# A mixture-of-experts kernel on one core: one shared step moved behind the rounds, the items' table moved from VectorE to GpSimd, the second expert matrix loaded later

## The chip, the core and the metric

The kernel runs on one core of a Trainium2 chip. The metric is the device time of one execution in microseconds (us), lower is better. The engines are TensorE (PE), VectorE (DVE), ScalarE (ACT), GpSimd (POOL) and SyncE (SP); SP, ACT and POOL also issue DMAs.

## What is computed

A conditioning step (a small product with a matrix chosen per sample) turns the input into T = 1024 tokens of D = 256 numbers, and the tokens go through a mixture of 16 experts, four to a token, with a shared part:

```python
xt = x.reshape(T, D)                                   # T = 1024, D = 256
probs = softmax(xt @ w_router)                         # E = 16 experts
top_w, top_i = top_k(probs, 4); top_w /= sum(top_w)
g = silu(einsum('td,edh->teh', xt, we1)) * einsum('td,edh->teh', xt, we3)   # H = 128
moe_out = einsum('teh,ehd->td', g * cw[:, :, None], we2)                    # cw: top_w of the chosen experts
shared = silu(xt @ ws1) * (xt @ ws3) @ ws2             # HS = 512
out = x + shared / 5 + moe_out * 4 / 5
```

## The kernel before, in words

**Shared part.** HS = 512 is cut into four units of 128, and the tokens into two halves of 512. One *shared step* `s` is one unit for one half: half `s % 2`, unit `s // 2`, steps 0 to 7. A step is `gate_up(s, 0)` and `gate_up(s, 1)` on PE (L892; six matmuls of 512 columns each, since the operands are split into a high and a low part), `shared_silu(s)` on ACT (L502), `gated(s)` on DVE (L618) and `down(s)` on PE (L904; eight matmuls of 256 columns). `STEPS` of the eight are done ahead of the rounds and the rest behind them.

**Routing.** DVE finds the four best experts of each token (L630 to L646). PE counts them per expert (`ranks`, L867), and DVE gives each of the 4096 (token, expert) results a slot, sorted by expert (L653 to L661). PE inverts that with one-hot matmuls (`choices`, L878), and DVE makes from it `token_i` (L709) and `back_i` (L712): which token stands in each slot and where its result goes.

**Items.** The slots make 32 tiles of 128. A tile that holds slots of two experts is worked on twice, so there are 47 *items* (tile, expert), two to a pair: 24 pairs. `item_bounds` (L670) and `item_rows` (L680), chains of small DVE instructions, compute the table of items; one matmul spreads it to all partitions (L887), and DVE writes from that the registers' tables and the masks (L720 to L724).

**Gathers and copies.** POOL gathers the rows of each tile with one indirect DMA (L445, 32 in all), once `token_done` is there. ACT copies tiles 0 to 3 into the ring `xt` (pairs 0 and 1, L536). From pair 2 on SP does it with one DMA a tile (`copy_pair`, L384), as soon as the tile has landed; `xt` has three places. On SP's queue stand, in this order: the loads of the shared and the experts' first matrices (L347), four loads of 512 KB of the experts' second matrix `w_2` (L365), then the copies from pair 2 on, with four more loads of matrices put behind some pairs (`LOAD_BEHIND`).

**Rounds.** Round `i` does on PE: the transposes of pair `i` (`turn_pair`, L950), the transposes of the gated rows of pair `i - 3` (L975), gate and up of pair `i - 1` (L991 for the first four pairs, which multiply once in plain float32; L997 after them, with high and low parts), and the product of pair `i - 3` with the second matrix (L1013). PE takes its instructions in the order in which they are written. DVE adds each item's result to `merged` (L791), and POOL scatters the merged tiles to `result` (L452).

**Behind the rounds.** The rest of the shared steps, then the results of each token are read back (L398) and weighted: for tiles 2 to 5 ACT multiplies them by the weights (`weigh`, L565) and DVE adds them up (`gather_pair`, L794); tiles 0 and 1 DVE does alone (L804), tiles 6 and 7 PE does with diagonal matrices (L1035). ACT's `weigh` is written behind all of its `shared_silu`:

```python
            for s in range(STEPS, LAST_STEP - 1):
                shared_silu(s)
            shared_silu(LAST_STEP - 1)
            for t in PAIR_TILES:
                weigh(t)
                weigh(t + 1)
```

Of the kernel before, what the change touches and what calls it, by code (L numbers as in the profile page):

```python
# [13 lines left out]
I32 = mybir.dt.int32  # L14
# [6 lines left out]
def adaln_ffn(nc, x, itok, cond_w, w_router, we1, we3, we2, ws1, ws3, ws2, out):  # L21
# [12 lines left out]
    STEPS = 2 * FRONT  # L34
    LAST_STEP = 2 * NSH
    UNITS = FRONT + E
    TK = TT * TOP_K
# [12 lines left out]
    LEAD = 6  # L50

    EARLY = 2

    LOAD_BEHIND = {8: UNITS - 2, 9: UNITS - 1, 11: UNITS, 13: UNITS + 1}
# [3 lines left out]
    ORDER = [0, 1, UNITS - LATE] + list(range(FRONT, UNITS - LATE)) + list(range(UNITS - LATE + 1, E + NSH))  # L58
    HI_ROWS = [15, 2, 3]
    HI_G = [[4, 5], [6, 7], [8, 9], []]  # L60
# [3 lines left out]
    SPLIT = {0: [9, 10], 1: [11, 12], 2: [13], 3: [14], 7: [16], 9: [17], 12: [18], 14: [19]}  # L64
    HI_BEHIND = {-1: [10], 0: [11, 12], 1: [13], 2: [14], 7: [16], 9: [17], 12: [18], 14: [19]}

    ZEROED = 4
    FREED = [T // P - 1, 2 * T // P]
# [8 lines left out]
    with ExitStack() as ctx:  # L77
# [50 lines left out]
        first_i = sb("first_i", [P, 1], I32)  # L128
# [14 lines left out]
        def early(first, tiles):  # L143
# [21 lines left out]
        span_i = later[:, 192:192 + 2 * E].bitcast(I32).rearrange("p (m e) -> p m e", e=E)  # L165
# [11 lines left out]
                  + [xt[:, FRONT, :, :].rearrange("p i d -> p (i d)")] + [raw[:, k, :] for k in range(4)])  # L177
# [7 lines left out]
        back_in = [w_lo[:, 2 * apart.index(t) + 2:2 * apart.index(t) + 4, :].rearrange("p e (k d) -> p (e k) d", d=D).bitcast(F32)  # L185
# [10 lines left out]
        item_ps = down_ps[1][1][:, 3 * TILES:3 * TILES + 4 * ITEMS_UP].rearrange("p (m n) -> p m n", m=4)  # L196
# [29 lines left out]
        route = sem("route")  # L226
        mask_done = sem("mask_done")
# [11 lines left out]
        w_in = [sem(f"w_in{n}") for n in range(E + NSH)]  # L239
# [51 lines left out]
        def shared_unit(u):  # L291
            return u if u < FRONT else UNITS + u - FRONT
# [36 lines left out]
        def _(sp):  # L329
# [5 lines left out]
            def load(n):  # L335
                if n < FRONT or n >= UNITS:
                    u = n if n < FRONT else n - UNITS + FRONT
                    sources = [w.rearrange("(p k) (s h) -> s p k h", k=KD, h=H)[u] for w in (ws1, ws3)]
                else:
                    sources = [w.rearrange("e (p k) h -> e p k h", k=KD)[n - FRONT] for w in (we1, we3)]  # L340

                if n >= UNITS - 2:
                    sp.wait_ge(t_gate_up, PLAIN)
                    sp.wait_ge(dve_lo, turn[n - (UNITS - 2) + FRONT] + 1)
# [16 lines left out]
            for n in range(2, UNITS - LATE):  # L361
                load(n)
            for q in range(4):
# [51 lines left out]
        def _(pool):  # L415
# [18 lines left out]

            pool.wait_ge(y_kept, 16)
# [22 lines left out]
        def _(act):  # L458
# [11 lines left out]
            def high(n):  # L470
# [3 lines left out]
                elif n >= E:  # L474
                    act.wait_ge(down_done, 2 * (n - E + 1))
# [103 lines left out]
        def _(dve):  # L579
# [38 lines left out]
            def gated(s):  # L618
# [3 lines left out]
                if s >= 2:  # L622

                    dve.wait_ge(down_done, 3 if s == 3 else s - 1)
# [31 lines left out]
            chain(dve.tensor_tensor(base_e[:, :], end_e[:, :], count, ALU.subtract))  # L656
# [13 lines left out]
            def item_bounds():  # L670

                chain(dve.tensor_copy(span_i[:, 0, :], base_e[:, :]))
                chain(dve.tensor_scalar(span_i[:, 1, :], end_e[:, :], float(P - 1), None, ALU.add))
                chain(dve.tensor_scalar(span_i[:, :, :], span_i[:, :, :], P.bit_length() - 1, None, ALU.logical_shift_right))
                chain(dve.tensor_tensor(spanned[:, :], span_i[:, 1, :], span_i[:, 0, :], ALU.subtract))
                chain(dve.scalar_tensor_tensor(out=sums[:, 1, :], in0=count, scalar=1.0, in1=spanned[:, :], op0=ALU.min, op1=ALU.mult))
                chain(dve.tensor_tensor_scan(end_i[:, :], ones_e[:, :], sums[:, 1, :], 0.0, ALU.mult, ALU.add))
                chain(dve.tensor_tensor(base_i[:, :], end_i[:, :], sums[:, 1, :], ALU.subtract))

            def item_rows():  # L680
                step(dve.tensor_scalar(ended[:, :], end_i[:, :], part[:, 0:1], None, ALU.is_le))
                chain(dve.tensor_scalar(begun[:, :], base_i[:, :], part[:, 0:1], None, ALU.is_le))
                step(dve.tensor_tensor(parts[:, 0:3, :], repeat(ended[:, :], 3), sums[:, :, :], ALU.mult))
                chain(dve.tensor_tensor(parts[:, 3, :], begun[:, :], count, ALU.mult))
                chain(dve.tensor_reduce(found[:, :], parts[:, :, :], AX.X, ALU.add))

                chain(dve.tensor_copy(first_i[:, :], found[:, 2:3]))
                chain(dve.tensor_scalar(first_i[:, :], first_i[:, :], P.bit_length() - 1, None, ALU.logical_shift_right))
                chain(dve.tensor_tensor(first_t[:, :], first_i[:, :], found[:, 1:2], ALU.subtract))
                chain(dve.tensor_scalar(first_t[:, :], first_t[:, :], part[:, 0:1], float(TILES - 1), ALU.add, ALU.min))  # L690
                step(dve.tensor_scalar(about[:, 0:1], found[:, 0:1], float(E - 1), None, ALU.min))
                step(dve.tensor_copy(about[:, 1:2], first_t[:, :]))
# [365 lines left out]
```

## Time and profile before

| | us |
|---|---|
| median of the runs shown (3) | 149.23 |
| lowest, highest | 148.73, 150.04 |
| the profiled execution, its own time | 149.68 |
| its span, first to last instruction | 147.8 |

The profile is of one execution. Busy times are per engine; matmuls are pipelined, and the ends of PE instructions are modelled. The chain of waits is followed back from the last instruction to what released it. In the timeline an "idle before" stands in square brackets with what ended it. A line "Lnnn" is a line of the kernel before, PEld is PE's weight load, and an engine's name with a q is its sequencer (SPq issues SP's DMAs).

### The profile page before, as it was taken

To read this page: it belongs to the slowest core of one execution; us is meant where nothing else is said; L and a number is where in the kernel's file an instruction comes from. 1 tells how busy PE (TensorE), PEld (TensorE's weight loads), DVE (VectorE), ACT (ScalarE), POOL (GpSimd) and SP (SyncE) were. 2 spreads that over 40 slices of the span, in tenths; PEclk is the share of its full clock that TensorE was granted. 3 is DMA by queue.
4 is the path that set the end of the run, shared out by engine and by line. 5 is a ranking of instruction groups with operands and counts; after the bars stand their busy time and mean duration, and the time that the engine had idled before them with its cause. 6 is when DMAs were issued, how large, how long until landed. Compare 5 with 4: busy or idle time off the path is not lost.

```text
span 147.8 us, 2807 instructions
## 1 busy us (share of the span) xinstructions
PE 137.1 (93%) x816; PEld 115.8 (78%) x816; DVE 102.6 (69%) x271; ACT 69.0 (47%) x158; POOL 66.6 (45%) x79
## 2 busy tenths in 40 slices
PE   5998999989898999997899999999999999999670
PEld 3338988868687778996799999999999978888560
DVE  1302875998848998873989998877577653157892
ACT  4003625999755553353444445468443431007910
POOL 0700000000777787774766785776577677100000
PEclk9999978999999999999999999999999999999998
DMA  2833898989934665678677765454442222399924
GB/s 43 281 68 83 238 282 261 351 250 300 351 108 133 201 212 157 200 203 254 216 238 213 233 229 197 159 216 177 174 151 108 106 100 95 90 379 412 379 75 142
DMA packets 23741, 29.81 MB, mean 202 GB/s; under 512 B 4112, under 2 KB 20496, under 8 KB 23600
## 3 DMA queue, kind: packets, MB, share of 16 engines
q1 hardware_dynamic: 19632, 19.86, 40.6%
q0 software_dynamic: 3120, 8.52, 17.9%
q10 hardware_dynamic: 976, 1.26, 2.7%
q8 instruction: 7, 0.11, 0.3%
q14 instruction: 6, 0.05, 0.1%
HBM read 17.58 MB, written 6.42 MB: 162 GB/s over the span
## 4 chain that ended last, share of the span: by engine, by line
PE 49%; DMA 22%; DVE 11%; POOL 6%; issue 5%; ACT 3%; SPq 1%; POOLq 1%; DVEq 1%; ACTq 0%
PE up_ps L997 15%; PE down_ps L1013 11%; PE gate_ps L950 5%; DMA store_t<-y_of,token_i 5%; POOL store_t L445 4%; DMA raw<-result 4%; DMA raw<-in_L_ffn_we 3%; PE down_ps L975 3%; PE down_ps L854 2%; PE up_ps L991 2%; ACT raw L567 2%; DMA itok_rows<-in_itok_B 2%; DMA g<-in_L_cond_weights,cond_idx 2%; DMA xt<-store_t 2%; PE down_ps L861 2%
## 5 line engine op out<-in xcount | busy, mean ns | idle before, releaser
L445 POOL DMA_INDIRECT store_t<-y_of,token_i x32 | 32.3, 1008 | 42.5 <-DVE token_i L709 29.7
L452 POOL DMA_INDIRECT result<-store_t,back_i x32 | 31.4, 980 | 12.9 <-DVE store_t L791 7.1
L791 DVE SCALAR_TENSOR_TENSOR store_t<-down_ps,valid,store_t 128x256 f32 x47 | 21.5, 458 | 8.5 <-DVE store_t L791 4.9
L1013 PE MATMUL down_ps<-w,gt 128*128 x94 | 24.4, 381 | 0.0
L997 PE MATMUL up_ps<-w_hi,x_hi 128*128 x78 | 23.6, 303 | 0.5 <-DVE x_lo L757 0.5
L997 PE MATMUL up_ps<-w_lo,x_hi 128*128 x78 | 22.0, 281 | 0.0
L997 PE MATMUL up_ps<-w_hi,x_lo 128*128 x78 | 21.9, 281 | 0.0
L547 ACT ACTIVATE gt<-down_ps 128x256 f32<-128x256 f32 (+1 forms) x24 | 9.1, 380 | 20.7 <-PE down_ps L975 20.6
L1013 PEld LDWEIGHTS down_ps<-w,gt 128*128 128x128 f32 x94 | 16.2, 190 | 1.9 <-issue 0.5
L555 ACT ACTIVATE sil<-up_ps 128x256 f32<-128x256 f32 (+1 forms) x24 | 9.1, 380 | 15.5 <-PE up_ps L997 11.6
L997 PEld LDWEIGHTS up_ps<-w_hi,x_hi 128*128 128x128 f32 x78 | 14.8, 189 | 0.7 <-issue 0.7
L950 PE MATMUL gate_ps<-ident,xt 128*128 128x128 f32 x94 | 14.4, 274 | 0.9 <-DMA xt<-store_t 0.8
L997 PEld LDWEIGHTS up_ps<-w_hi,x_lo 128*128 128x128 f32 x78 | 14.8, 190 | 0.0
L950 PEld LDWEIGHTS gate_ps<-ident,xt 128*128 128x128 f32 x94 | 11.5, 140 | 4.3 <-DMA xt<-store_t 2.1
L997 PEld LDWEIGHTS up_ps<-w_lo,x_hi 128*128 128x128 f32 x78 | 14.7, 189 | 0.0
L757 DVE TENSOR_TENSOR x_lo<-gate_ps,x_hi 128x512 fp32r<-128x512 f32 (+1 forms) x20 | 13.4, 672 | 1.3 <-ACT x_hi L551 0.8
L610 DVE TENSOR_TENSOR w_lo<-raw,w_hi 128x512 fp32r<-128x512 f32 x17 | 11.1, 689 | 2.3 <-ACT w_hi L476 2.0
L762 DVE TENSOR_TENSOR g<-sil,up_ps 128x256 f32<-128x256 f32 (+1 forms) x24 | 9.9, 411 | 3.0 <-ACT sil L555 2.8
L551 ACT ACTIVATE x_hi<-gate_ps 128x512 fp32r<-128x512 f32 (+1 forms) x20 | 11.6, 582 | 0.0
L625 DVE TENSOR_TENSOR g<-sil,up_ps 128x512 f32<-128x512 f32 x8 | 5.5, 685 | 8.9 <-PE up_ps L899 6.6
L836 PE MATMUL down_ps<-sil 128*128 128x512 f32 x16 | 9.6, 764 | 1.5 <-DVE sil L580 1.5
L476 ACT ACTIVATE w_hi<-raw 128x512 fp32r<-128x512 f32 x17 | 10.1, 622 | 1.8 <-DMA raw<-in_L_ffn_we 1.8
(153 smaller groups left out, 240.5 us busy)
## 6 DMA issues: line engine op xcount, KB each, us to landing
xt<-store_t SPq DMA_DIRECT2D x43, 128.0 KB
raw<-in_L_ffn_we SPq DMA_DIRECT2D x30, 128.0 KB, 3.3
w<-in_L_ffn_we SPq DMA_DIRECT2D x4, 512.0 KB, 6.3
w_lo<-result SPq DMA_DIRECT2D x4, 512.0 KB, 6.6
raw<-result SPq DMA_DIRECT2D x4, 512.0 KB, 7.0
acc<-in_x SPq DMA_DIRECT2D x2, 512.0 KB, 4.6
y_of<-store_t ACTq DMA_DIRECT2D x1, 1024.0 KB, 6.3
out<-acc SPq DMA_DIRECT2D x3, 256.0 KB, 2.1
```

The source lines that it names most:

```text
L445: pool.indirect_dma_start(xs[:, j, :], None, y_of, bass.IndirectOffsetOnAxis(ap=token_i[:, j:j + 1], axis=0),).then_inc(tile_in[j % TT], 16)
L452: pool.indirect_dma_start(result, bass.IndirectOffsetOnAxis(ap=back_i[:, j:j + 1], axis=0), merged[:, j, :], None,).then_inc(result_out[j ...
L476: act.activation(high_of(n), raw_at[n], ACT.Copy).then_inc(act_hi, 1)
L551: act.activation((x_hi[:, b, :, :] if n >= PLAIN else x_f[b])[:, 0:m, :], xt_ps[b][:, 0:m, :], ACT.Copy).then_inc(t_x_hi, 1)
L610: dve.tensor_tensor(low_of(n), raw_at[n], high_of(n).bitcast(F32), ALU.subtract).then_inc(dve_lo, 1)
L757: dve.tensor_tensor(x_lo[:, b, 0:m, :], xt_ps[b][:, 0:m, :], x_hi[:, b, 0:m, :].bitcast(F32), ALU.subtract).then_inc(t_x_lo, 1)
L762: dve.tensor_tensor(t_gated[:, b, 0:m, :], t_sil[:, b, 0:m, :], gu_ps[b][:, 0:m, H:2 * H], ALU.mult).then_inc(t_g, 1)
L791: dve.scalar_tensor_tensor(out=into, in0=out_ps[n % 2][:, h, :], scalar=valid[:, it:it + 1], in1=into, op0=ALU.mult, op1=ALU.add).then_inc ...
L836: pe.matmul(row_ps[0][:, :], warm[:, 0:P], warm, start=True, stop=True)
L950: last = pe.transpose(xt_ps[b][:, h, k * P:(k + 1) * P], xt[:, r, h, k * P:(k + 1) * P], ident[:, :])
L997: last = pe.matmul(gu_ps[b][:, h, :], (x_hi, x_lo)[a][:, b, h, k * P:(k + 1) * P], pair_of(w, experts[h], k), start=(m == 0), stop=(m == 3 ...
L1013: last = pe.matmul(out_ps[b][:, h, :], gt[:, b, h, :], w2_of(experts[2 + h]), start=True, stop=True)
```

## The change

Four edits.

1. `STEPS` goes from 4 to 3. Step 3 (unit 1, second half) is done behind the rounds with steps 4 to 7. Its matrices are loaded a second time (`AGAIN`, behind pair 14) and split again, since their place is used by an expert in between. `down` of step 3 waits until all items are merged.
2. [...] One scan stays on DVE, between its second and third group of `rows_hot`.
3. PE does the table's matmul straight behind `choices`.
4. SP issues the four `w_2` loads after the fourth gather has landed (`tile_in[3]`); PE waits for them at the first product with them and no longer at the first transposes.

The diff, cut to what matters:

```diff
-    STEPS = 2 * FRONT
+    STEPS = 2 * FRONT - 1
+    AGAIN = E + NSH
+    NEAREST = 1.5 * 2 ** 23
-    LOAD_BEHIND = {8: UNITS - 2, 9: UNITS - 1, 11: UNITS, 13: UNITS + 1}
+    LOAD_BEHIND = {8: UNITS - 2, 9: UNITS - 1, 11: UNITS, 13: UNITS + 1, 14: AGAIN}
...
@@ SP
             for n in range(2, UNITS - LATE):
                 load(n)
+
+            sp.wait_ge(tile_in[2 * EARLY - 1], 16)
             for q in range(4):
                 e = slice(q * E // 4, (q + 1) * E // 4)
                 sp.dma_start(w_2[:, e, :], we2[e].rearrange("e h d -> h e d")).then_inc(w_2_in, 16)
@@ POOL
+            def step(ins):
+                built[0] += 1
+                ins.then_inc(table, 1)
+            def chain(ins):
+                step(ins)
+                pool.wait_ge(table, built[0])
+            def whole_tiles(v):
+                chain(pool.tensor_scalar(v, v, -(P - 1) / 2, 1.0 / P, ALU.add, ALU.mult))
+                chain(pool.tensor_scalar(v, v, NEAREST, None, ALU.add))
+                chain(pool.tensor_scalar(v, v, -NEAREST, None, ALU.add))
+            def item_bounds():
+                step(pool.tensor_copy(span_f[:, 0, :], base_e[:, :]))
+                chain(pool.tensor_scalar(span_f[:, 1, :], end_e[:, :], float(P - 1), None, ALU.add))
+                whole_tiles(span_f[:, :, :])
...
+                pool.tensor_tensor(sums[:, 1, :], begun[:, :], spanned[:, :], ALU.mult).then_inc(spanned_done, 1)
+                pool.wait_ge(ended_done, 1)
+                chain(pool.tensor_tensor(base_i[:, :], end_i[:, :], sums[:, 1, :], ALU.subtract))
...
+            pool.wait_ge(counts_done, 1)
+            item_bounds()
+            item_rows()
             pool.wait_ge(y_kept, 16)
             pool.wait_ge(token_done, 1)
@@ DVE
             rows_hot(0)
             gated(0)
-            for c in range(1, TOP_K):
-                rows_hot(c)
+            rows_hot(1)
+            dve.wait_ge(spanned_done, 1)
+            dve.tensor_tensor_scan(end_i[:, :], ones_e[:, :], sums[:, 1, :], 0.0, ALU.mult, ALU.add).then_inc(ended_done, 1)
+            rows_hot(2)
+            rows_hot(3)
...
-            item_bounds()
-            item_rows()
-            gated(2)
             dve.wait_ge(items_out, 1)
...
-            low(LO_FRONT[0])
-            gated(3)
-            for n in LO_FRONT[1:]:
+            gated(2)
+            for n in LO_FRONT:
                 low(n)
@@ PE, ahead of the rounds
             gate_up(2, 0)
             choices()
+            item_rows()
             gate_up(2, 1)
-            gate_up(3, 0)
-            gate_up(3, 1)
-            item_rows()
+            pe.wait_ge(items_done, 4)
             down(1, [0])
+            pe.wait_ge(back_done, 1)
+            down(1, [1])
             down(2)
-            pe.wait_ge(back_done, 1)
-            pe.wait_ge(items_done, 4)
-            down(1, [1])
...
-            pe.wait_ge(w_2_in, 16 * 5)
             turn_pair(0)
-            down(3)
```

PE ahead of the rounds, from the last matmuls of `choices` to the first transposes. Before, both halves of the gate and up of step 3 stand ahead of the table's matmul (L889), and the table's matmul ahead of the products L912:

```order
L883 MATMUL down_ps<-store_t 128x96 x7
L899 MATMUL up_ps<-y_hi,w_hi 128x512 [waits g_done]
...
L899 MATMUL gate_ps<-y_hi,w_hi 128x512 [waits silu_done]
...
L899 MATMUL up_ps<-y_hi,w_hi 128x512 [waits g_done]
...
L889 MATMUL down_ps<-store_t 128x192 [waits item_table]
L912 MATMUL down_ps<-w,g 128x256 [waits g_done]
...
L912 MATMUL down_ps<-w,g 128x256 [waits g_done,items_done,back_done]
```

After (lines of the changed kernel: L917 is `choices`, L923 the table's matmul, L933 gate and up, L946 the products):

```order
L917 MATMUL down_ps<-store_t 128x96 x7
L923 MATMUL down_ps<-store_t 128x192 [waits item_table]
L933 MATMUL up_ps<-y_hi,w_hi 128x512 [waits g_done]
...
L946 MATMUL down_ps<-w,g 128x256 [waits g_done,items_done]
L946 MATMUL down_ps<-w,g 128x256
L946 MATMUL down_ps<-w,g 128x256 [waits g_done,back_done]
L946 MATMUL down_ps<-w,g 128x256
L946 MATMUL down_ps<-w,g 128x256 [waits g_done]
L946 MATMUL down_ps<-w,g 128x256 x3
```

Twelve matmuls of 512 columns are gone from here, and the matmul that waits for the table stands before the up half of step 2.

POOL after the change: 28 small instructions stand ahead of the first gather (here the first and last ones; L462 to L488 are the table, L507 the gathers):

```order
L440 AFFINE_SELECT store_t<-store_t 128x128
L462 COPY store_t<-base_e 128x16
L463 TENSOR_SCALAR store_t<-end_e 128x16
...
L487 TENSOR_SCALAR about<-found,first_t 128x2
L488 TENSOR_TENSOR store_t<-ident,about 48x192
L507 DMA store_t<-y_of,token_i 128x256 x32
```

Before, the gathers stood straight behind the constants.

ACT behind the rounds: before, four Silu stand ahead of the weighting of tile 2.

```order
L547 ACTIVATE gt<-down_ps 128x128 [waits t_g_turned]
L508 ACTIVATE sil<-gate_ps 128x512 [waits g_done,gate_done] x4
L567 ACTIVATE raw<-raw,top_w 128x256 [waits back2]
```

After, there are five:

```order
L609 ACTIVATE gt<-down_ps 128x128 [waits t_g_turned]
L570 ACTIVATE sil<-gate_ps 128x512 [waits g_done,gate_done] x5
L629 ACTIVATE raw<-raw,top_w 128x256 [waits back2]
```

The weighting comes one shared step later in ACT's order.

## Rows read from the trace of the kernel before

**Rows 1.** The profile page: busy time, share of the span, instructions by engine.
```profile
PE 137.1 (93%) x816; PEld 115.8 (78%) x816; DVE 102.6 (69%) x271; ACT 69.0 (47%) x158; POOL 66.6 (45%) x79
```

**Rows 2.** Busy time of each engine by stretch of the span.
```profile
core 0: us, PE busy (x) PEld busy (x) DVE busy (x) ACT busy (x) POOL busy (x), PEclk, DMA share, GB/s
...
44.60:52.40 7.80, 7.21 (x37) 5.52 (x35) 7.54 (x13) 3.68 (x8) 5.97 (x7) 1.00 0.59 166
52.40:121.40 69.00, 67.72 (x478) 62.47 (x479) 53.44 (x116) 32.75 (x82) 47.71 (x49) 1.00 0.57 187
121.40:139.00 17.60, 17.04 (x76) 13.98 (x74) 9.31 (x16) 6.93 (x16) 3.88 (x4) 1.00 0.69 264
```

**Rows 3.** The chain of waits, 36 to 53 us: start, length, what.
```profile
36.02 0.20 DVE token_i L709
36.27 0.75 issue
37.02 1.00 POOL store_t L445
...
40.83 0.95 POOL store_t L445
...
46.24 3.20 DMA store_t<-y_of,token_i
...
49.56 2.81 DMA xt<-store_t
...
52.41 0.66 PE gate_ps L950 x4
```

**Rows 4.** PE's timeline, 47 to 53 us: start, length, line, instruction.
```profile
47.87 1.89 PE L991 MATMUL up_ps<-raw,sil 128*128 x8
49.81 0.66 PE L950 MATMUL gate_ps<-ident,xt 128*128 128x128 f32 x4
50.32 1.99 PE L991 MATMUL up_ps<-raw,g 128*128 x8
```

**Rows 5.** The timeline behind the rounds: ACT and DVE.
```profile
129.12 0.60 ACT L508 ACTIVATE sil<-gate_ps 128x512 f32<-128x512 f32 x1 [3.91 <-PE gate_ps L899]
133.63 0.60 ACT L508 ACTIVATE sil<-gate_ps 128x512 f32<-128x512 f32 x1 [3.91 <-PE gate_ps L899]
134.45 6.50 ACT L567 ACTIVATE raw<-raw,top_w 128x256 f32<-128x256 f32 x16 [0.22 <-DMA raw<-result]
137.78 1.23 DVE L798 TENSOR_TENSOR raw<-raw 128x1024 f32<-128x1024 f32 x1 [0.24 <-ACT raw L567]
143.81 1.29 DVE L744 SCALAR_TENSOR_TENSOR acc<-down_ps,acc 128x512 f32<-128x512 f32 x2
```

**Rows 6.** The timeline: two early instructions of POOL, two places of DVE.
```profile
6.56 0.12 POOL L428 MEMSET ones_e<- 128x16 f32 x1
6.76 0.29 POOL L430 TENSOR_SCALAR_AFFINE_SELECT ident<-ident 128x128 f32<-128x128 f32 x1
...
25.26 0.17 DVE L656 TENSOR_TENSOR base_e<-end_e,sums 128x16 f32<-128x16 f32 x1
...
30.79 4.00 DVE L700 TENSOR_SCALAR store_t<-store_t 128x128 bf16<-128x128 bf16 x24
```

**Rows 7.** The `w_2` loads (issue ns; first, last start), landing; ACT's copy of tile 3.
```profile
L365 SPq DMA_DIRECT2D w<-in_L_ffn_we x4: 434/507/617, 32.2 to 33.8; - x4
...
DMA to landing us min/median/max: 4.5/6.3/7.6
...
43.64 0.42 ACT L536 ACTIVATE xt<-store_t 128x256 f32 x1 [0.40 <-DMA store_t<-y_of,token_i]
```

**Rows 8.** PE's waits from 53 to 121 us: line, releaser, us in total, times, longest.
```profile
PE gate_ps L950 <- DMA xt<-store_t: 0.8, 1, 0.8
PE up_ps L997 <- DVE x_lo L757: 0.5, 1, 0.5
```

**Rows 9.** The stretch of low PE clock, columns as in rows 2.
```profile
20.10:23.50 3.40, 3.40 (x10) 2.65 (x9) 3.10 (x21) 1.31 (x3) 0.00 (x0) 0.50 0.86 251
```

More of the change, by code:

```diff
@@ L226, in adaln_ffn @@
         route = sem("route")
+        counts_done = sem("counts_done")
+        table = sem("table")
+        spanned_done = sem("spanned_done")
+        ended_done = sem("ended_done")
         mask_done = sem("mask_done")
@@ L238, in adaln_ffn @@
         items_done = sem("items_done")
-        w_in = [sem(f"w_in{n}") for n in range(E + NSH)]
+        w_in = [sem(f"w_in{n}") for n in range(AGAIN + 1)]
         w_2_in = sem("w_2_in")
@@ L289, in low_of, with unit_of @@
             return w_lo[:, w_slot(n), :]
-        def shared_unit(u):
-            return u if u < FRONT else UNITS + u - FRONT
+        def unit_of(s):
+            u = s // 2
+            return AGAIN if s == STEPS else u if u < FRONT else UNITS + u - FRONT
         def w13(w, m, k):
@@ new lines, in item_rows @@
+            def item_rows():
+                step(pool.tensor_scalar(ended[:, :], end_i[:, :], part[:, 0:1], None, ALU.is_le))
+                chain(pool.tensor_scalar(begun[:, :], base_i[:, :], part[:, 0:1], None, ALU.is_le))
+                step(pool.tensor_tensor(parts[:, 0:3, :], repeat(ended[:, :], 3), sums[:, :, :], ALU.mult))
+                chain(pool.tensor_tensor(parts[:, 3, :], begun[:, :], count, ALU.mult))
+                for w in (E // 2, E // 4, E // 8):
+                    chain(pool.tensor_tensor(parts[:, :, 0:w], parts[:, :, 0:w], parts[:, :, w:2 * w], ALU.add))
+                chain(pool.tensor_tensor(spread(found[:, :], 1), parts[:, :, 0:1], parts[:, :, 1:2], ALU.add))
+                chain(pool.tensor_copy(first_t[:, :], found[:, 2:3]))
+                whole_tiles(first_t[:, :])
+                chain(pool.tensor_tensor(first_t[:, :], first_t[:, :], found[:, 1:2], ALU.subtract))
+                chain(pool.tensor_scalar(first_t[:, :], first_t[:, :], part[:, 0:1], float(TILES - 1), ALU.add, ALU.min))
+                step(pool.tensor_scalar(about[:, 0:1], found[:, 0:1], float(E - 1), None, ALU.min))
+                step(pool.tensor_copy(about[:, 1:2], first_t[:, :]))
+                chain(pool.tensor_scalar(first_t[:, :], first_t[:, :], -float(P), None, ALU.mult))
+                chain(pool.tensor_scalar(about[:, 2:4], found[:, 2:4], first_t[:, 0:1], None, ALU.add))
+                pool.tensor_tensor(spread_items, repeat(ident[0:ITEMS_UP, 0:ITEMS_UP], 4), spread(about[0:ITEMS_UP, :], ITEMS_UP),
+                                  ALU.mult).then_inc(item_table, 1)
@@ L655, in _ @@
             chain(dve.tensor_tensor_scan(end_e[:, :], ones_e[:, :], count, 0.0, ALU.mult, ALU.add))
-            chain(dve.tensor_tensor(base_e[:, :], end_e[:, :], count, ALU.subtract))
+            dve.tensor_tensor(base_e[:, :], end_e[:, :], count, ALU.subtract).then_inc(counts_done, 1)
+            dve.wait_ge(counts_done, 1)
             chain(dve.tensor_tensor(slot_te[:, :, :], repeat(base_e[:, :], TT), rank_v[:, 0:TT, :], ALU.add))
@@ L668, in _ @@
             chain(dve.tensor_copy(row_f[:, :], row_i[:, :]))
[L670 to L692, printed above, removed]
-                chain(dve.scalar_tensor_tensor(out=about[:, 2:4], in0=first_t[:, 0:1].to_broadcast((P, 2)), scalar=-float(P), in1=found[:, 2:4],
-                                               op0=ALU.mult, op1=ALU.add))
-                dve.tensor_tensor(spread_items, repeat(ident[0:ITEMS_UP, 0:ITEMS_UP], 4), spread(about[0:ITEMS_UP, :], ITEMS_UP),
-                                  ALU.mult).then_inc(item_table, 1)
             def rows_hot(c):
```

50 lines of the change are left out of this document (26 added, 24 removed).

## The prediction, made before the changed kernel was run

> **What bounds the kernel now.** I read the page first, then the busy time by stretch, then the chain of waits, then the timeline at the two ends. PE is busy for 93% of the span [rows 1], and in the stretch of the rounds it is busy for 67.72 of 69.00 us [rows 2]: there the time is PE's. Its only waits there are one of 0.8 and one of 0.5 us [rows 8]. The interesting places are the entry to the rounds and the stretch behind them.
>
> At the entry two limits meet. The chain of waits goes from `token_i` (ready at 36.22) over POOL's first gather at 37.02, through one gather every 1.27 us (the fourth is at 40.83, three behind the first), to the eighth gather at 46.24, which takes 3.20 to land, and SP's copy of it into `xt`, 2.81, to the transposes of pair 3 at 52.41 [rows 3]. PE's own timeline arrives at the same moment: gate and up of pair 0 from 47.87 to 49.76, transposes of pair 2 at 49.81, gate and up of pair 1 until 52.31 [rows 4]. So PE's work ahead of pair 3 and the supply of pair 3 end within 0.1 us of each other. Taking work from PE alone in front of pair 3 gains next to nothing: PE takes instructions in written order, and the transposes of pair 3 stand ahead of all that follows.
>
> Behind the rounds, ACT does its last Silu at 133.63 to 134.23 and begins to weight the results at 134.45, released by a DMA after 0.22 us of idle; DVE's additions begin at 137.78 when ACT has done the first two tiles, and run in one chain to 145.10 and the output [rows 5]. There, too, two limits meet: the results' round trip, and PE's shared steps, which feed ACT's last Silu.
>
> **The change part by part.** All sums are made against the profiled execution's own 149.68 us, which is 0.45 over the median of 149.23.
>
> *Step 3 behind the rounds: +4.29.* One shared step behind the rounds takes what lies between two Silu, 133.63 - 129.12 = 4.51 us, with PE full in it (17.04 of 17.60 busy) [rows 5, 2]. After the change five steps precede the weighting in ACT's order, not four, so the last Silu ends at 138.74 if the rounds end where they did. The results have landed by 134.45, so the 0.22 of idle goes and ACT begins 4.51 - 0.22 = 4.29 us later; DVE's chain of 7.3 us (137.78 to 145.10) and the output behind it move by the same amount. Nothing else stands in that chain: DVE's own tiles and its last `gated` would end some 2 us before ACT has weighted tiles 2 and 3, and PE's diagonals before DVE's last addition.
>
> *Step 3 gone from the front: 0.* PE loses about 4.5 us of work ahead of pair 1's transposes. By the above it then waits for pair 2 (transposes at 49.81) and pair 3 (52.41) [rows 3, 4]. What remains is whether these two arrive earlier or later.
>
> *The table on POOL: first gather 1.2 us later (bounds 0 and 4.2).* The trace has no such small POOL instruction behind another. Nearest rows: a 16-element memset and the instruction that waits for it start 0.20 apart, a 128-element one takes 0.29 and with the gap of 0.08 before it 0.37 [rows 6]. The eight in front of the scan run from 25.5 (`base_e` is there at 25.43) and are done, at either price, before DVE comes to the scan, about 32.3 (its second group of eight ends there: 30.79 + 8 x 0.167). The 20 behind it start at 32.5: at 0.20 they end at 36.5, at 0.37 at 39.9. I take 0.27, between the rows and nearer to the small one, since most have 16 elements or fewer: 37.9, and 0.3, what lies between gathers at that pace beside 0.95 to 1.00 of work [rows 3], gives a first gather at 38.2 in place of 37.02. `token_i` itself is hardly touched (one scan of 0.2 in DVE's row). PE waits for the table from about 36 to 37.9, but its front is then done by 43, and pair 2 comes ten us later: no cost. The upper bound lets each also wait for a DVE instruction (0.42 each, first gather at 41.2).
>
> The Trainium skill, SBUF — State Buffer, "Who interferes with whom", states that VectorE and GpSimd share one port pair that is an exclusive lock, taken by VectorE's fast copies and `tensor_scalar` and by its instructions with two SBUF inputs; the `rows_hot` group (24 in 4.00 us [rows 6]) would be of that kind. No row here has both engines in such instructions at once; by the rule the table would come near the upper bound, which is a rival below.
>
> *The `w_2` loads behind the fourth gather: pair 3 another 2.9 us later (bounds 0 and 3.5).* Tile 3 landed 2.8 us after its issue (40.83, ACT's copy at 43.64 was released by it [rows 7]). From then SP issues four loads of 512 KB, some 0.5 each. Before, they were issued at 32.2 to 33.8 and landed 4.5 to 7.6 us after their own issues, that is at 36.7 to 41.4, one behind the other, 9.2 us from the first issue to the last landing [rows 7]. The same from 43.7 ends at 52.9 (without counting the later first gather again). SP's copies of pair 2 are now issued behind these loads on the same queue. That loads on that queue land one after another is why I take it that the copies come last: 53.0, not 49.8. Pair 3's copies are there by then too, since the gathers have their own queue, and PE reaches pair 3's transposes after those of pair 2 and the gate and up of pair 1, 2.3 us of work [rows 4]: 55.3 in place of 52.41, +2.9. The lower bound is that the copies share the wires and come in time; the upper that the gathers slow the loads by their own 0.5 MB.
>
> *The rest: 0.* A second load of 256 KB, one more ACT split (0.62) and one more DVE split (0.69) fall into round 16, where DVE and ACT have slack (53.44 and 32.75 busy of 69.00 [rows 2]); without that cover at most 0.7. DVE's own table work stood beside PE's step 3, so its going gives nothing to the path.
>
> Sum: 149.68 + 4.29 + 1.2 + 2.9 - 1.3 = 156.8; against the median, 0.45 less, **156.4**.
>
> **The rivals.**
> - *Only the end gets longer.* The table is in time and the copies are not held: the rounds end where they did. 149.23 + 4.29 = 153.5. For it: the DMA engines are busy for only 0.59 of the stretch 44.6 to 52.4 [rows 2]. Against it: 2 MB more go into just that stretch, ahead of the copies.
> - *GpSimd is slow* (the lock, or 0.42 an instruction): first gather at 41.2, 3.0 later than taken: 156.4 + 3.0 = 159.4.
> - *PE's clock falls.* PE has little to do between about 47 and 54. In the trace it ran at 1.2 GHz, half, from 20.1 to 23.5 [rows 9], behind a stretch of 32-column matmuls, at 2.4 else. The same length at half speed inside the rounds costs 3.4 / 2 = 1.7: 158.1.
> - *No slower after all.* If PE's work were what holds pair 3, the rounds would start 4.5 us earlier with step 3 gone, and give back the 4.29 at the end: 149.23 + 4.29 - 4.5 = 149.0. It decides from where pair 3's copy lands before 48.1 (52.37 - 4.29). Against it: with every gather at 1.25 us the eighth starts at 45.8, and 2.8 + 2.8 for landing and copy gives 51.4 even with free wires.
>
> **How the numbers follow.** Chances: forecast 0.47, only the end 0.19, slow GpSimd 0.15, clock 0.13, no slower 0.04, something else 0.02. The range holds the first four with their bounds: from 153.0, the end alone with pair 3 half a microsecond early, to 160.0, slow GpSimd with some of the clock. A measurement of this kernel can tell about 1% from no change, here 1.5 us; all but the last two cases are over that: slower 0.94, the same 0.03, faster 0.03.
>
> **What would show it.** Right: the first gather at about 38.2; the `w_2` loads issued after 44 and landed near 54, the copies of pair 2 just behind them; PE with two idle stretches of together over 5 us between 36 and 54, and hardly any in the rounds; ACT's weighting released by its own last Silu and no longer by a DMA, four us or more after the results landed. Wrong: transposes of pair 3 at or before 52.4, a weighting that still waits for a DMA, or an item table on POOL that ends after 40.

## The result, and the profile after

The changed kernel takes **161.82 us** (median of 10 runs, 160.45 to 162.97); the kernel before, on the same chip, 148.57 (median of 10, 147.07 to 150.72). The ratio is **1.0866, 95% interval 1.0807 to 1.0925**: slower by 13.25 us. The forecast was 156.4 with a range of 153.0 to 160.0. The sign was right; the median lies 1.8 us above the range, and the fastest run 0.45. The ten runs of the changed kernel lie in two groups, 160.45 to 161.02 and 162.61 to 162.97, the profiled run belongs to the upper one, and ratios here leave out runs that were disturbed, which is why two of the kernels below have no interval.

The profiled run of the changed kernel took 163.19 us (span 161.4), 13.51 more than the 149.68 of the one before. Five points of the traces cut the difference into terms that can be set against those of the sum (times from the chain and the timelines shown below; the prediction's terms are written as it put them, 3.2 being pair 2 at 53.0 and not at 49.81):

| stretch | before | after | difference | predicted |
|---|---|---|---|---|
| start to first gather | 37.02 | 39.04 | +2.02 | +1.2 |
| first gather to transposes of pair 2 | 12.79 | 19.40 | **+6.61** | +3.2 |
| pair 2 to transposes of pair 3 | 2.60 | 4.53 | +1.93 | -0.3 |
| pair 3 to the end of the last merge | 70.18 | 69.00 | -1.18 | -1.3 |
| last merge to the end of the last addition | 22.51 | 26.70 | +4.19 | +4.29 |
| sum | | | +13.57 | +7.1 |

So the end and the rounds came out as worked out. The miss lies ahead of 63 us: 0.8 at the start, 3.4 ahead of pair 2, 2.2 ahead of pair 3. The last merge of the kernel before, for the last two rows (the other times of before are in [rows 3], [rows 4] and [rows 5]):

```profile
122.11 0.48 DVE L791 SCALAR_TENSOR_TENSOR store_t<-down_ps,valid,store_t 128x256 f32 x1 [0.24 <-DVE store_t L791]
```

The page of the changed kernel: busy time (it answers to [rows 1]), granted clock and bytes moved, in 40 slices of 4.04 us:

```profile
PE 140.6 (87%) x816; PEld 119.5 (74%) x816; DVE 100.3 (62%) x253; ACT 69.6 (43%) x159; POOL 73.9 (46%) x107
...
PEclk9999969999599655999999999999999999999997
...
GB/s 56 240 65 126 288 259 329 281 87 0 97 150 375 354 136 130 130 132 229 228 236 216 231 227 267 171 221 165 168 161 97 100 102 97 262 402 374 67 65 130
```

PE has as many matmuls as before and a share of 87% in place of 93. The slices 13 and 14 (48.4 to 56.5 us) now move 375 and 354 GB/s, and the clock falls from the second of them on.

Busy time by stretch, to be read against [rows 2] (same columns):

```profile
core 0: us, PE busy (x) PEld busy (x) DVE busy (x) ACT busy (x) POOL busy (x), PEclk, DMA share, GB/s
...
44.60:58.45 13.85, 4.62 (x25) 3.36 (x23) 8.03 (x14) 4.26 (x9) 7.66 (x8) 0.83 0.86 283
58.45:62.80 4.35, 4.35 (x13) 3.52 (x14) 0.00 (x0) 0.60 (x1) 1.89 (x2) 0.50 0.37 125
62.80:131.40 68.60, 68.60 (x482) 63.68 (x481) 52.08 (x112) 33.91 (x83) 45.27 (x47) 0.99 0.54 181
```

Ahead of pair 2 (44.60 to 58.45) PE is busy for 4.62 of 13.85 us while the DMA engines are busy for 0.86 of the time; before, PE was busy for 7.21 of 7.80 there and the DMA engines for 0.59. From 58.45 to 62.80 PE is full, but at 0.50 of its clock. In the rounds it is now full (68.60 of 68.60).

The chain of waits, to be read against [rows 3]:

```profile
32.27 0.11 DVE store_t L741
...
32.45 0.24 POOL store_t L469
...
38.30 0.50 POOL store_t L488
...
39.04 1.10 POOL store_t L507
...
45.44 4.86 DMA store_t<-y_of,token_i
...
50.41 7.98 DMA xt<-store_t
...
58.44 1.12 PE gate_ps L982 x4
59.56 3.41 PE up_ps L1021 x8
62.97 0.85 PE gate_ps L982 x4
```

Before, this chain ran over the eighth gather (3.20 to land) and pair 3's copy (2.81). Now it runs over the sixth gather (4.86) and a copy of pair 2 that takes 7.98. Pair 3 is no longer late by itself: it follows pair 2 after PE's gate and up of pair 1 (L1021).

PE's timeline there (before: [rows 4]) and its waits in the whole span (before: [rows 8]):

```profile
41.42 4.71 PE L946 MATMUL down_ps<-w,g 128*128 128x256 f32 x16
45.96 1.27 PE L982 MATMUL gate_ps<-ident,xt 128*128 128x128 f32 x8
...
58.44 1.12 PE L982 MATMUL gate_ps<-ident,xt 128*128 128x128 f32 x4 [8.79 <-DMA xt<-store_t]
```

```profile
PE gate_ps L982 <- DMA xt<-store_t: 8.8, 1, 8.8
PE down_ps L923 <- POOL store_t L488: 3.0, 1, 3.0
```

PE's front is done at 46.1, some 3 us later than the prediction's 43: the table came later, and behind the wait for it PE ran at 0.50 of its clock from 40.2 to 43.6. Pair 2 was not there before 58.4 either way, so this costs nothing here; PE spends what it gained in one wait of 8.79 us. No wait of 0.8 or 0.5 in the rounds is left.

Behind the rounds (before: [rows 5]), ACT and DVE:

```profile
147.54 0.60 ACT L570 ACTIVATE sil<-gate_ps 128x512 f32<-128x512 f32 x1 [3.92 <-PE gate_ps L933]
148.03 6.48 ACT L629 ACTIVATE raw<-raw,top_w 128x256 f32<-128x256 f32 x16
...
131.49 0.48 DVE L825 SCALAR_TENSOR_TENSOR store_t<-down_ps,valid,store_t 128x256 f32 x1 [0.24 <-DVE store_t L825]
...
157.38 1.29 DVE L778 SCALAR_TENSOR_TENSOR acc<-down_ps,acc 128x512 f32<-128x512 f32 x2
```

The weighting follows the last Silu without idle time and no longer waits for a DMA, as forecast.

### The profile page after: what moved, and what is told of

Same layout as the page of the kernel before. It is cut to its first block, busy times and chain, and to the rows that moved or that the text cites. A ratio compares the mean times of both kernels' runs of the same rounds, so it can differ in the third digit from the quotient of the medians.

```text
span 161.4 us, 2820 instructions
## 1 busy us (share of the span) xinstructions
PE 140.6 (87%) x816; PEld 119.5 (74%) x816; DVE 100.3 (62%) x253; ACT 69.6 (43%) x159; POOL 73.9 (46%) x107
## 4 chain that ended last, share of the span: by engine, by line
PE 65%; DMA 14%; DVE 9%; POOL 6%; issue 3%; DVEq 0%; ACTq 0%; SPq 0%; POOLq 0%
PE up_ps L1027 17%; PE down_ps L1044 13%; PE gate_ps L982 6%; DMA xt<-store_t 5%; PE gate_ps L933 4%; PE up_ps L933 4%; PE down_ps L946 4%; PE up_ps L1021 4%; PE down_ps L1005 3%; POOL store_t L507 3%; DMA store_t<-y_of,token_i 3%; PE down_ps L888 2%; DMA itok_rows<-in_itok_B 2%; PE down_ps L895 2%; DMA g<-in_L_cond_weights,cond_idx 2%
## 5 line engine op out<-in xcount | busy, mean ns | idle before, releaser
L507 POOL DMA_INDIRECT store_t<-y_of,token_i x32 | 30.9, 965 | 21.5 <-PE gate_ps L982 15.1
L982 PE MATMUL gate_ps<-ident,xt 128*128 128x128 f32 x94 | 15.2, 286 | 8.8 <-DMA xt<-store_t 8.8
L982 PEld LDWEIGHTS gate_ps<-ident,xt 128*128 128x128 f32 x94 | 12.3, 147 | 11.9 <-DMA xt<-store_t 9.2
L672 DVE TENSOR_TENSOR w_lo<-raw,w_hi 128x512 fp32r<-128x512 f32 x18 | 11.9, 695 | 0.4
L613 ACT ACTIVATE x_hi<-gate_ps 128x512 fp32r<-128x512 f32 (+1 forms) x20 | 11.6, 582 | 0.0
L570 ACT ACTIVATE sil<-gate_ps 128x512 f32<-128x512 f32 x8 | 4.8, 594 | 14.8 <-PE gate_ps L933 14.8
```

The source lines that it names most:

```text
L507: pool.indirect_dma_start(xs[:, j, :], None, y_of, bass.IndirectOffsetOnAxis(ap=token_i[:, j:j + 1], axis=0),).then_inc(tile_in[j % TT], 16)
L613: act.activation((x_hi[:, b, :, :] if n >= PLAIN else x_f[b])[:, 0:m, :], xt_ps[b][:, 0:m, :], ACT.Copy).then_inc(t_x_hi, 1)
L672: dve.tensor_tensor(low_of(n), raw_at[n], high_of(n).bitcast(F32), ALU.subtract).then_inc(dve_lo, 1)
L982: last = pe.transpose(xt_ps[b][:, h, k * P:(k + 1) * P], xt[:, r, h, k * P:(k + 1) * P], ident[:, :])
```

## The experiments

Three theories were open for the 6.61 us ahead of pair 2. In the expectations, A is that the late `w_2` loads hold the copies by their place ahead of them on SP's queue; C is that the bytes do it, whichever queue they are on, since loads, gathers and copies share the same DMA engines; B is that the table on POOL is the main cost. D is the rival of the step behind, that it costs nothing. For C speak the rows of the `w_2` loads in the changed kernel (issue, landing; before: [rows 7]) and of the gathers up to 62 us:

```profile
L373 SPq DMA_DIRECT2D w<-in_L_ffn_we x4: 379/510/1482, 45.7 to 48.2; - x4
...
DMA to landing us min/median/max: 4.2/6.7/9.6
```

```profile
L507 POOL DMA_INDIRECT store_t<-y_of,token_i x14: 941/946/1435, 39.0 to 61.6; - x14
...
DMA to landing us min/median/max: 2.7/4.9/7.1
```

The last load lands at about 48.2 + 9.6 = 57.8, 12.1 us after the first issue at 45.7; before it was 9.2. The gathers, on their own queue, take up to 7.1 us, 2.7 where no load is beside them.

**e1, `w_2` at its old place**, and the rest of the change as it is.

```diff
@@ SP, changed kernel
-            sp.wait_ge(tile_in[2 * EARLY - 1], 16)
```

> The changed kernel with the w_2 loads back at their old place (no wait for the fourth gather). Theory A (the loads stand in SP's ring ahead of the copies of pair 2 and hold them): copies of pair 2 land about 2.0 us later than before (the first gather's delay alone), transposes of pair 2 near 52, no half clock after 50; total 148.6 + 4.3 (end) + 2.0, less up to 1.3 given back in the rounds: 153.6 to 154.9. Rival B (the table on POOL is the main cost): still over 158.

Measured: 157.46, the median of 153.53, 155.46, 159.46 and 159.66. The first two lie beside the range expected of A; the other two lie over B's 158, left no trace, and what made them longer stays open. So the totals alone do not decide; the trace does. In the profiled run (155.46) the first gather is 2.7 us behind `token_i`, as in the changed kernel, but pair 2 follows 12.46 us later (51.73), not 19.40. PE's wait:

```profile
PE gate_ps L981 <- DMA xt<-store_t: 2.3, 2, 1.7
```

The 8.8 is 2.3, 1.7 of it for pair 2. The place of the `w_2` loads is the main cost ahead of the rounds, and the table isn't.

**e4, the kernel before with that one edit.**

```diff
@@ SP, kernel before
+            sp.wait_ge(tile_in[2 * EARLY - 1], 16)
             for q in range(4):
@@ PE
-            pe.wait_ge(w_2_in, 16 * 5)
             turn_pair(0)
...
+                        pe.wait_ge(w_2_in, 16 * 5)
```

> The kernel before with the w_2 loads behind the fourth gather, and nothing else of the change. Theory A: transposes of pair 2 near 56.4 in place of 49.8, half clock behind it, end of the kernel unchanged: 148.6 + 6.6 + 0 to 2 - 1.3 = 154 to 156. Rival B: not over 150.

Measured: 155.69 (153.28 to 156.37; no interval), against 148.64 for the kernel before beside it. Pair 2 comes 18.36 us behind the first gather, 5.6 later than before, though PE's front and the table are the old ones:

```profile
PE gate_ps L951 <- DMA xt<-store_t: 5.6, 1, 5.6
```

The edit alone makes the loss that the whole change shows there.

**e2, the loads on another queue.** ACT issues the `w_2` loads, behind its four copies, so that they don't stand ahead of SP's copies any more.

```diff
@@ changed kernel
@@ SP
-            sp.wait_ge(tile_in[2 * EARLY - 1], 16)
...
-                sp.dma_start(w_2[:, e, :], we2[e]...).then_inc(w_2_in, 16)
@@ ACT, behind its copies of tiles 0 to 3
...
+                act.dma_start(w_2[:, e, :], we2[e]...).then_inc(w_2_in, 16)
```

> The changed kernel with the w_2 loads issued at the same time, but from ACT's queue, behind ACT's copies of the first four tiles. Theory A (order in SP's ring): pair 2's copies no longer stand behind the loads; transposes of pair 2 near 54, total about 156 to 157. Rival C (the wires: 2 MB of loads beside eight gathers, whichever queue): transposes of pair 2 still near 58, total about 161.

Measured: 158.98, ratio 1.0736 (1.059 to 1.0882), between A and C; the interval reaches up to the changed kernel's 1.0866, so the trace has to decide. Its chain ahead of pair 2, and the `w_2` loads (issue, landing):

```profile
44.14 3.53 DMA store_t<-y_of,token_i
...
47.78 7.31 DMA xt<-store_t
...
55.14 1.01 PE gate_ps L980 x4
```

```profile
L596 ACTq DMA_DIRECT2D w<-in_L_ffn_we x4: 402/529/893, 44.8 to 46.4; - x4
...
DMA to landing us min/median/max: 4.5/7.4/11.6
```

From the first `w_2` issue (44.83) to pair 2 it takes 10.3 us; in the changed kernel 58.44 - 45.70 = 12.7. So the order on SP's queue is worth some 2 us (1.7 counted from the first gather). (Issuing the loads also makes ACT late with the Silu of pair 0, by 2.6 us for PE; PE's wait for pair 2's copy, 3.0, comes behind that and covers it.) But a copy of 128 KB on a queue without loads still takes 7.31 and not 2.81: the rest goes with the bytes beside it. The Trainium skill, DMA: Bandwidth & Descriptors, "Queues, rings and completion order", has each DMA engine take turns between the rings that have work for it. The trace agrees: on a ring of its own the copy lands at 55.09, ahead of the last load (46.4 + 11.6 = 58.0), where in the changed kernel it came 0.6 us behind it.

**e8, half the bytes.** e4 with two of the four loads at the old place; the other two stand ahead of the copies on SP's queue as in e4.

```diff
@@ SP, e4
-            sp.wait_ge(tile_in[2 * EARLY - 1], 16)
             for q in range(4):
+                if q == 2:
+                    sp.wait_ge(tile_in[2 * EARLY - 1], 16)
```

> The kernel of e4 with two of the four w_2 loads at their old place, so that only 1 MB comes behind the fourth gather. Theory C (all that moves then shares the wires, so the hold goes by the bytes): from the first gather to the transposes of pair 2 about 15.5 us, between 12.8 before and 18.4 in e4; total about 151.5. Rival A (the place in SP's ring, whatever the bytes): over 17, total as e4, 154 to 156.

Measured: 151.48, ratio 1.0204 (1.0061 to 1.0347); pair 2 comes 15.32 us behind the first gather. Without the edit it is 12.79, with all four loads 18.36: half the bytes cost 2.5 of 5.6. This alone does not part A from C, since with half the loads there is also less ahead of the copies on SP's queue. The chain of e8 does:

```profile
43.76 6.08 DMA store_t<-y_of,token_i
...
49.96 2.36 DMA xt<-store_t
```

The copy of pair 2, on the loads' queue, takes 2.36 here; what is late is the gather, on POOL's own queue, with 6.08; in the kernel before none of the gathers up to 60 us whose landing the trace has took more than 3.8. So in e8 it is the bytes that cost, and not the place ahead of the copies. The same stretch up to pair 2, first of e4, then of e8 (columns as in [rows 2]):

```profile
44.60:55.72 11.12, 5.05 (x28) 3.90 (x26) 10.12 (x17) 3.52 (x7) 6.98 (x7) 0.92 1.00 331
```

```profile
44.60:52.36 7.76, 4.74 (x25) 3.69 (x23) 7.48 (x13) 3.23 (x7) 5.93 (x7) 1.00 0.82 269
```

11.12 us x 331 GB/s = 3.68 MB in e4, and 7.76 x 269 = 2.09 MB in e8: 1 MB less is 1.6 MB less by the time pair 2 is in, 3.4 us less (3.0 counted from the first gather). The cost follows the bytes, so C holds, with some 2 us of A in the changed kernel by e2.

**e3, PE filled while it waits.** Is it the low clock that makes pair 2 to pair 3 take 4.53 us? 24 matmuls of 512 columns go ahead of pair 2's transposes; their products are used by nothing, and the output is the same.

```diff
@@ PE, changed kernel, ahead of turn_pair(2)
+                    pe.wait_ge(added, 2)
+                    for f in range(24):
+                        pe.matmul(down_ps[0][0][:, :], high_of(3)[:, 0:P], y_hi[:, 0, 0:HALF], start=True, stop=True)
```

> The changed kernel with 24 more matmuls of 512 columns on PE (results not used) while it waits for pair 2. If the half clock after the wait comes from PE's idle time: clock 1.0 in 54 to 64, transposes of pair 2 to those of pair 3 in 2.6 us and not 4.5, total 159.5 to 160. If the clock has no part in it: the same 161.8.

Measured: 161.7, ratio 1.0847 (1.0698 to 1.0995): no gain in the total. The stretch from 50 to 70 us, first of the changed kernel, then of e3:

```profile
50.00:70.00 20.00, 11.56 (x49) 10.02 (x50) 6.67 (x13) 4.60 (x11) 8.91 (x10) 0.74 0.62 207
```

```profile
50.00:70.00 20.00, 16.90 (x86) 14.08 (x86) 8.47 (x17) 6.00 (x14) 11.04 (x11) 1.00 0.75 253
```

The clock stays at 1.00, and by the chain pair 3 follows pair 2 after 2.73 us and not 4.53. Counted from `token_i` the end comes 2.3 us earlier than in the changed kernel's trace; but `token_i` itself, which lies ahead of the edit, was at 38.09 in this run and not at 36.31 (the last section has what goes with that), and the medians are equal, with an interval of 2.2 us to either side. So the low clock did cost about 2 us in the trace that was shown; how much of it stands in the median stays open.

**e6, the table on POOL alone**, in the kernel before. The table's matmul stays at its old place on PE, behind step 3; of the change's order on PE only the products behind it are taken over.

```diff
@@ POOL, kernel before
+            pool.wait_ge(counts_done, 1)
+            item_bounds()
+            item_rows()
             pool.wait_ge(y_kept, 16)
@@ DVE (and the scan between two groups of rows_hot, as in the change)
-            item_bounds()
-            item_rows()
@@ PE
             item_rows()
+            pe.wait_ge(items_done, 4)
             down(1, [0])
-            down(2)
             pe.wait_ge(back_done, 1)
-            pe.wait_ge(items_done, 4)
             down(1, [1])
+            down(2)
```

> The kernel before with the items' table on POOL, and nothing else of the change (four steps ahead, w_2 at its old place). Theory A: the first gather comes 1.9 us later (2.7 after token_i in place of 0.8), pair 3 about 1.9 later, of which up to 1.3 is given back in the rounds; total 149.2 to 150.5. Rival (POOL's work also slows DVE and choices): token_i itself later, total over 151.

Measured: 150.44, ratio 1.0099 (1.0045 to 1.0154), that is 1.6 us by the medians. In the trace the first gather comes 2.76 us behind `token_i`, before 0.81: 1.95 later. Pair 3 (56.74) comes 2.4 later than before, counted from `token_i`; but the rounds give 1.6 of it back (expected: up to 1.3), and the last addition is only 0.5 later. So between 0.5 and 1.6 of the 1.95 is paid. As the rival has it, `token_i` itself is late in this trace, at 38.14; but in e5, whose table is on DVE, it is at 37.82, so the table on POOL is not needed for that.

**e7, the scan earlier.** In the changed kernel POOL waits 2.81 us for the scan that DVE does behind `gated(0)` and a group of `rows_hot`.

```diff
@@ DVE, changed kernel
             rows_hot(0)
+            dve.wait_ge(spanned_done, 1)
+            dve.tensor_tensor_scan(end_i[:, :], ones_e[:, :], sums[:, 1, :], 0.0, ALU.mult, ALU.add).then_inc(ended_done, 1)
             gated(0)
             rows_hot(1)
```

(The two lines are gone from behind `rows_hot(1)`.)

> The changed kernel with DVE's scan for the table ahead of gated(0), so that POOL need not wait for it some 2.8 us. Theory A (the chain of 28 POOL instructions and its wait set the first gather): first gather about 1 us after token_i in place of 2.7, the rest moves with it; total 1.7 less than the changed kernel, near 159. Rival: the gathers' wires decide (12 us of loads, gathers and copies), so that little comes of it: within 0.5 of 160.9.

Measured: 158.98, ratio 1.0754 (1.0624 to 1.0883), as Theory A had it, though the interval reaches up to the changed kernel's 1.0866. In the trace the first gather is 1.12 us behind `token_i` (before 0.81), so the place of the scan made all but 0.3 us of the table's delay. The rows of POOL in the changed kernel, to be read against [rows 6]:

```profile
25.95 0.71 POOL L463 TENSOR_SCALAR store_t<-end_e 128x16 f32<-128x16 f32 x1
...
27.80 1.09 POOL L465 TENSOR_TENSOR store_t<-store_t 128x16 f32<-128x16 f32 x1
...
32.45 0.23 POOL L469 TENSOR_TENSOR store_t<-store_t,sums 128x16 f32<-128x16 f32 x1 [2.81 <-DVE store_t L741]
...
35.05 0.22 POOL L478 TENSOR_TENSOR found<-store_t 128x4 f32<-128x4 f32 x1
35.33 0.19 POOL L480 COPY first_t<-found 128x1 f32<-128x1 f32 x1
35.61 0.19 POOL L456 TENSOR_SCALAR first_t<-first_t 128x1 f32<-128x1 f32 x1
```

The 20 instructions behind the scan run from 32.45 to 38.80, 0.32 each. One on a single element per partition still starts 0.28 behind the last: 0.19 of work and 0.09 until it starts, waiting for its predecessor.

**e5, the step behind alone**, in the kernel before.

```diff
-    STEPS = 2 * FRONT
+    STEPS = 2 * FRONT - 1
+    AGAIN = E + NSH
...
@@ PE
-            gate_up(3, 0)
-            gate_up(3, 1)
...
-            down(3)
```

(And the second load and splits of its matrices, as in the change.)

> The kernel before with one shared step behind the rounds, and nothing else of the change (table on DVE, w_2 at its old place). Theory A: gathers and copies come when they came, so transposes of pair 2 near 49.8 and of pair 3 near 52.4; the end, from the last merge to DVE's last addition, is 26.7 in place of 22.5; total 148.6 + 4.2 = 152.8. Rival D (the rounds begin earlier by the step that is gone): 148.5.

Measured: 153.49, ratio 1.0311 (1.0197 to 1.0425). The last merge ends at 122.53 (before: 122.59), the last addition 26.70 us later (before: 22.51). Most of PE's time that is freed in front goes into a wait for the table:

```profile
PE down_ps L889 <- DVE store_t L697: 3.2, 1, 3.2
```

D, which expected 148.5, is refuted: the supply did not let the rounds begin a step earlier, and pair 3 comes 15.0 us behind the first gather, before 15.4. Whether the step brought the rounds nothing at all is less sure. `token_i` was at 37.82 in this trace, 1.6 later than before; counted from it the last merge ends 1.7 us earlier than before here, and at the same time in e9, whose front is the same kernel.

**e9, e5 with another order behind the rounds.** ACT weights tiles 2 and 3 ahead of its last Silu, and DVE combines and adds accordingly earlier.

```diff
@@ ACT, e5
-            shared_silu(LAST_STEP - 1)
-            for t in PAIR_TILES:
-                weigh(t)
-                weigh(t + 1)
+            weigh(2)
+            weigh(3)
+            shared_silu(LAST_STEP - 1)
+            weigh(4)
+            weigh(5)
@@ DVE
-            for s in range(STEPS, LAST_STEP - 1):
+            for s in range(STEPS, LAST_STEP - 2):
                 gated(s)
             for t in OWN_TILES:
                 combine(t)
+            gated(LAST_STEP - 2)
+            gather_pair(2)
             gated(LAST_STEP - 1)
...
-            gather_pair(2)
```

> The kernel of e5 with another order behind the rounds: ACT weights tiles 2 and 3 ahead of its last Silu, DVE combines its own tiles ahead of the last gated but one and adds up tiles 2 and 3 ahead of the last gated. Theory A (the 4.2 at the end come from the order on ACT and DVE, not from PE's work): last merge to last addition near 24, total near 150.1. Rival (PE's step itself is the end): 26.7 and 152.8 as in e5.

Measured: 152.02, ratio 1.0234 (1.0116 to 1.0352). The weighting starts at 134.77, where [rows 5] has 134.45, yet the last merge to the last addition takes 24.99 us:

```profile
134.77 3.31 ACT L569 ACTIVATE raw<-raw,top_w 128x256 f32<-128x256 f32 x8 [0.47 <-DMA raw<-result]
```

```profile
140.71 0.68 DVE L628 TENSOR_TENSOR g<-sil,up_ps 128x512 f32<-128x512 f32 x1
...
146.93 0.69 DVE L745 SCALAR_TENSOR_TENSOR acc<-down_ps,acc 128x512 f32<-128x512 f32 x1 [0.88 <-PE down_ps L1030]
```

In the trace 1.7 of the 4.2 us come back; by the medians it is 1.5, and the intervals of e5 and e9 overlap. Then the last addition waits for PE's last product: PE's own work behind the rounds is 4.5 us longer and becomes the limit. Some 0.5 of it is the new order's own: PE waited 0.54 for DVE's last `gated` (140.71), which now stands behind the addition of tiles 2 and 3. The expectation of 24 us and 150.1 took too much back.

**e10, all three costs taken back at once:** the changed kernel with `w_2` at its old place (e1), the scan early (e7) and e9's order behind the rounds; the diffs are those three.

> The changed kernel with w_2 at its old place, the scan ahead of gated(0) and the order of e9 behind the rounds. If the three terms are all that costs: first gather about 1.1 after token_i, transposes of pair 3 near where they were, last merge to last addition 25.0 in place of 22.5; total 148.6 + 0.3 + 2.5 = 151.4. If something else in the change costs (the fifth split, the wait of PE for the table): over 153.

Measured: 151.38, ratio 1.0166 (1.002 to 1.0311). What is left is mostly the end: last merge to last addition 24.55 us, 2.0 over before. One thing came otherwise than expected: pair 3 is at 54.26, 16.8 us behind the first gather and not 15.4; the rounds give that back (last merge at 122.91, before 122.59). Nothing else in the change costs much, and no version here beats the kernel before.

The parts alone against the kernel before beside them: 4.6 us (e5), 1.6 (e6), 7.0 (e4; 5.8 by its trace). Their sum of 12.0 to 13.2 is nearly the 13.25 of the whole change.

## Why the prediction was right or wrong

- *The sign, and the end (+4.29): right.* +4.19 in the trace, the same 26.70 us in e5.
- *Step 3 gone from the front, 0: right as far as is shown.* e5 moves the last merge by 0.06 us; counted from `token_i` it gained 1.7 us in e5 and nothing in e9. The entry to the rounds was set by the supply of pairs 2 and 3 as much as by PE.
- *Given back in the rounds, -1.3: right,* -1.18, but in part by luck: the first microsecond of it was run at half clock. At full clock, in e3, the same stretch takes 68.4 us and not 69.0, so that more was given back than forecast.
- *The table on POOL, +1.2: too small by 0.8, within its bounds.* The start (32.5) was right; the step that failed is the pace: "I take 0.27, between the rows and nearer to the small one". It was 0.32. Size hardly matters to such an instruction here: on one element it still starts 0.28 behind the one it waits for. The rival of a slow POOL came in part, at 39.04 and not at 41.2. For the lock between DVE and POOL that it named speaks little: beside `rows_hot`, the eight instructions from 32.45 to 35.05 start 0.325 apart, and the eleven smaller ones behind them, to 38.30, 0.295. That is at most 0.25 us in all. In e7, where more of them run beside `rows_hot` (29.40 to 33.53), the same nineteen take 6.23 us (28.97 to 35.20) in place of 5.85. The Trainium skill (SBUF — State Buffer, "Who interferes with whom") lets one of the two engines block the other for a whole instruction; these traces show some tenths of a microsecond of it.
- *The `w_2` loads behind the fourth gather, pair 2 at 53.0 and pair 3 +2.9: this step failed.* The mechanism was the forecast one (the copies came behind the last load); the size was half of what came. Two sentences of the step were wrong. First, "The same from 43.7 ends at 52.9": the length of 9.2 us was taken over from a place in which other bytes moved. The window of the loads before, and then of the loads in the changed kernel:

```profile
32.20:41.40 9.20, 8.72 (x64) 6.81 (x63) 8.12 (x44) 7.41 (x17) 3.46 (x4) 1.00 0.95 304
```

```profile
45.70:57.84 12.14, 3.51 (x18) 2.38 (x17) 6.93 (x12) 3.85 (x8) 6.87 (x7) 0.84 0.93 307
```

  The rate is the same, 304 and 307 GB/s; the bytes are 9.20 x 304 = 2.80 MB and 12.14 x 307 = 3.73 MB. Late, the 2.1 MB of `w_2` share the DMA engines with 1.0 MB of gathers and the first copies. This gives 2.9 of the missing 3.4 us; the copies came 0.6 behind the last load, not 0.1, which is the other 0.5. (The first load was issued when it was forecast, 6.7 us behind the first gather.) Second, "Pair 3's copies are there by then too, since the gathers have their own queue": a queue of their own did not keep the gathers at 2.8 us (4.9 to 7.1, e2's copy 7.31). That pair 3 was in time all the same is luck: pair 2 was so late. The bound of 3.5 counted the gathers' bytes at "0.5 MB"; it was twice that and the copies. A slip beside this: the "2.3 us of work" between pair 2 and pair 3 is 2.5 by its own rows (49.81 to 52.31).
- *PE's clock falls: it came beside the forecast, not in its place.* The low stretch was expected inside the rounds; it lay over the wait and pair 1 (columns as in [rows 9]):

```profile
53.90:64.10 10.20, 5.66 (x19) 4.84 (x20) 0.68 (x2) 1.50 (x3) 2.38 (x3) 0.50 0.58 205
```

  PE did 5.66 us of work there at 0.50 of its clock (1.2 GHz), behind more than 4 us in which it waited. Half of that, 2.8, is the most that it can have cost; 1.9 of it is the row pair 2 to pair 3 of the table above. How much of it stands in the median, e3 leaves open.
- *The range* treated these as rivals of which one comes true. Three came together: the forecast, part of the slow POOL, part of the clock. That, and the `w_2` bound, is why 161.8 was outside.

## What to carry to other kernels

When a transfer is moved, its length is not moved with it: count all bytes that want the DMA engines in the new stretch, on every queue, and divide by the rate that a full stretch of the trace shows (here 3.7 MB at some 305 GB/s). A queue of its own protects a small transfer that the critical path waits for only in part (some 2 of 7 us in e2); keeping the bytes out of its stretch does (e1). And where an entry has two limits that end within 0.1 us of each other, taking work from one gains little (0 to 1.7 of 4.5 us in e9 and e5), while what is added to the other is paid (e4: 5.6 us of waiting, 5.8 in its trace's time).

## What the runs showed of the hardware

- A copy of 128 KB took 2.81 us with the DMA engines at 0.59, and 7.98 (same queue as four 512 KB loads) or 7.31 (another queue) beside those loads; gathers went from 2.7 to as much as 7.1 us in the changed kernel.
- POOL's instructions on 1 to 48 elements per partition, nearly all waiting for the one before, took 0.31 us on average from start to start (32.45 to 38.30); two of the first took 0.71 and 1.09 us. Both came at the same instructions in e6 and e7.
- `token_i`, whose own work was hardly edited, was ready between 34.72 and 38.15 us in the traces of these kernels. It goes with the clock that PE was granted ahead of it. From 8 to 34 us that is 1.00 in the two traces in which `token_i` is ready first (e2 and e7, 34.7 and 34.8), 0.87 in the three in which it is last (e3, e5 and e6, 37.8 to 38.1), and 0.93 in the other seven (36.2 to 36.6), whichever parts of the change they have. For e7, the kernel before and e6:

```profile
8.00:34.00 26.00, 25.05 (x164) 20.04 (x163) 18.25 (x81) 16.15 (x35) 7.36 (x23) 1.00 0.73 223
```

```profile
8.00:34.00 26.00, 24.83 (x135) 19.91 (x133) 16.74 (x75) 14.38 (x32) 0.00 (x0) 0.93 0.75 223
```

```profile
8.00:34.00 26.00, 23.75 (x124) 19.46 (x123) 14.83 (x63) 12.46 (x26) 3.37 (x8) 0.87 0.76 223
```

  That the clock is the cause is not shown by an experiment. Traces are best compared from such a point on, and not from the start of the span.
